# A decoder layer: setup work moved into other stages, a deviation by GpSimd's power, and new instruction orders

### Which function is being tuned?

```python
def layernorm(x):
    m, v = mean(x), var(x)
    return (x - m) / sqrt(v + 1e-5)

x = layernorm(x + self_attention(x))          # masked, softmax(q k / 4) v, then Wo
x = layernorm(x + cross_attention(x, ctx))    # per-head q, k, v of 16 x 16, then Wo
w1, w2 = round8(W_in), round8(W_out)          # 127 / max|w| per row or column
h = gelu(round16(x) @ w1 + b_in)              # 32767 / max|x| over the tensor
x = layernorm(x + round16(h) @ w2 + b_out)
```

### Which lines change?

The masks are made by GpSimd within the self-attention's block; VectorE, no longer GpSimd, sets the tiles of ones there, and TensorE waits for each only where it first uses it. The first feed-forward weight is loaded and rounded in the self-attention's first steps; the second is loaded at the self-attention's end and rounded at the head of the cross-attention's VectorE program. What stays at the head of the feed-forward is the peak, the turned copies and the gain; a Gelu there loads its table. In the cross-attention, Ln, Exp and the Newton step are replaced by one `pow` with -0.5 on GpSimd. All eight lists of words have a new order, as have SyncE's DMAs in both attentions.

```diff
-SELF_PE = """s q0 s s q1 e s e s e k0 e s e s k1 s s e wo e e pv e s s e e pv s e s pv s e e v nm pv"""
-SELF_ACT = """q0 e e e q1 e e k0 p2q k1 e e e e p2k e e e ln e e nm"""
-SELF_DVE = """s tb s q0 s norm s s q1 s s t2 s s k0 y k1 s s ta s s s xo v"""
-SELF_POOL = """resid m m m m m p3q m m m p3k m m neg"""
+SELF_PE = """s s q0 q1 s e s e k0 e s e s k1 s e s e wo e s s e e pv s e e s pv e s e s v e pv nm pv"""
+SELF_ACT = """q0 e q1 e e k0 e k1 p2q e e e p2k e e e e e e ln e nm"""
+SELF_DVE = """tb s s norm q0 s s q1 s s t2 k0 k1 s s s s y s s s s ta xo v"""
+SELF_POOL = """m m m m p3q m m m m p3k m m neg resid"""
...
# self-attention, SyncE: xb's load before xT's, nmT's before xo's store, and
+                    if whole_batch(a) == 1:
+                        ffn.load_w1(sp, ffn_in[0])
...
             run_thirds(sp, nb, step, -3)
+            ffn.load_w2(sp, ffn_in[1], ffn_in[2], ffn_in[3])
...
         @block.gpsimd
         def _(pool):
-            for i in range(3):
-                nc.gpsimd.memset(kst[i][srows:P, :, :], 1.0).then_inc(ones_set, 1)
-                pool.wait_ge(ones_set, 2 * i + 1)
-                nc.gpsimd.memset(v[i][:, :, :, dh:dh + 1], 1.0).then_inc(ones_set, 1)
-                pool.wait_ge(ones_set, 2 * i + 2)
+            n_made = make_masks(nc, pool, made, ident_f, ident_b, mask0, mask1, mask2, sq)
...
         @block.tensor
         def _(pe):
             pe.wait_ge(ready, n_const)
-            pe.wait_ge(ones_set, 6)
-            pe.wait_ge(banks_set, 2)
...
             def scores_max(b, u):
                 if u == 0:
+                    if whole_batch(b) == 0:
+                        pe.wait_ge(made, N_MADE)
...
         @block.vector
         def _(dve):
-            dve.wait_ge(ready, n_const)
-            dve.wait_ge(ones_set, 6)
             for i in range(2):
                 nc.vector.memset(o_bank[i][:], 0.0).then_inc(banks_set, 1)
+            for i in range(3):
+                nc.vector.memset(kst[i][srows:P, :, :], 1.0).then_inc(ones_set, 1)
+                nc.vector.memset(v[i][:, :, :, dh:dh + 1], 1.0).then_inc(ones_set, 1)
+            dve.wait_ge(ones_set, 6)
+            dve.wait_ge(ready, n_const)
...
+                if new is not None and whole_batch(new) == 0:
+                    ffn.round_w1(dve)
...
-CROSS_PE = """x s s x2t s e e s q e s s e wo s e s e v e pv e pv pv nm k pv"""
-CROSS_ACT = """k x p2k x2t e e q p2q e e e e e e ln nm xo"""
-CROSS_DVE = """tb k s s norm s s t2 q s s y s s bn v newton ta peak"""
-CROSS_POOL = """p3k p3q neg resid"""
+CROSS_PE = """x s s x2t s e e s q e s e s wo s s e e v pv e pv e pv nm pv k"""
+CROSS_ACT = """k x x2t p2k e e q e e p2q e e e e nm xo"""
+CROSS_DVE = """tb k s s norm s s t2 q s s y s s bn peak v shift ta"""
+CROSS_POOL = """p3k p3q neg rstd resid"""
...
# cross-attention, SyncE: xin's load first and cT's after the first key part,
# xo's store after the query parts, xT's store last; GpSimd:
+            nc.gpsimd.memset(power[:], -0.5).then_inc(ones_set, 1)
+            pool.wait_ge(ones_set, 7)
...
+                    elif kind == "rstd" and end is not None:
+                        lone_wait(pool, ready, n_const, (var_ready, end.count(1, 1)), (xo_ready, end.count(2, 0)))
+                        nc.gpsimd.tensor_tensor(rstd[:], var[:], power[:], ALU.pow).then_inc(rstd_ready, 1)
...
-                    elif kind == "ln" and end is not None:
-                        act.wait_ge(var_ready, end.count(1, 1))
-                        wait(act, rstd_ready, end.count(1, 0))
-                        nc.scalar.activation(rstd0[:], var[:], ACT.Ln).then_inc(rstd0_ready, 1)
-                        act.wait_ge(rstd0_ready, end.count(2, 1))
-                        nc.scalar.activation(rstd0[:], rstd0[:], ACT.Exp, scale=-0.5).then_inc(rstd0_ready, 1)
...
         @block.vector
         def _(dve):
+            for i in range(2):
+                nc.vector.memset(o_bank[i][:], 0.0).then_inc(banks_set, 1)
+            ffn.round_w2(dve)
             dve.wait_ge(ready, n_const)
             dve.wait_ge(ones_set, 6)
-            for i in range(2):
-                nc.vector.memset(o_bank[i][:], 0.0).then_inc(banks_set, 1)
...
-                    elif kind == "newton" and end is not None:
+                    elif kind == "shift" and end is not None:
                         o = end
-                        dve.wait_ge(rstd0_ready, o.count(2, 2))
-                        nc.vector.tensor_tensor(newton[:], var[:], rstd0[:], ALU.mult).then_inc(newton_step, 1)
-                        dve.wait_ge(newton_step, o.count(2, 1))
-                        nc.vector.scalar_tensor_tensor(newton[:], newton[:], -0.5, rstd0[:], ALU.mult, ALU.mult).then_inc(newton_step, 1)
-                        dve.wait_ge(newton_step, o.count(2, 2))
-                        wait(dve, xo_ready, o.count(2, 0))
-                        nc.vector.scalar_tensor_tensor(rstd[:], newton[:], 1.5, rstd0[:], ALU.add, ALU.mult).then_inc(rstd_ready, 1)
                         dve.wait_ge(rstd_ready, o.count(1, 1))
                         nc.vector.scalar_tensor_tensor(shift[:], mv[:, :, 0], -1.0, rstd[:], ALU.mult, ALU.mult).then_inc(shift_ready, 1)
```

More of the change, by code:

```diff
@@ L73, in count, with whole_batch @@
         return self.n * per_batch + k
+def whole_batch(b):
+    return b.n if isinstance(b.turn, int) else None
 def run_thirds(engine, n_batches, step, first=-2):
@@ L122, in unit, with self_attention @@
     return 1, 3 * (u - 8), min(3, 16 - 3 * (u - 8)), 164
-def self_attention(nc, nb, d, heads, xT_in, x_in, weights, x_out, ident_f, ident_b, mask0, mask1, mask2):
+def self_attention(nc, nb, d, heads, xT_in, x_in, weights, x_out, ident_f, ident_b, mask0, mask1, mask2, made, ffn, ffn_in):
     wqk, wv, wo, bqk, bv, bo = weights
@@ L238, in step @@
             def step(ahead, new, front, attend, end):
+                if attend is not None:
+                    t = attend
+                    lone_wait(sp, ready, n_const, (y_ready, t.count(1, -2)))
+                    sp.dma_start(xb[t.slot][:], x_in[t.n].rearrange("(t p) e -> p t e", p=P)).then_inc(xb_loaded[t.slot], 16)
                 if ahead is not None:
@@ L242, in step @@
                     sp.dma_start(xT[a.slot][:], xT_in[a.n].rearrange("k p c -> p k c")).then_inc(xT_loaded[a.slot], 16)
-                if attend is not None:
-                    lone_wait(sp, ready, n_const, (y_ready, attend.count(1, -2)))
-                    sp.dma_start(xb[attend.slot][:], x_in[attend.n].rearrange("(t p) e -> p t e", p=P)).then_inc(xb_loaded[attend.slot], 16)
+                    if whole_batch(a) == 1:
+                        ffn.load_w1(sp, ffn_in[0])
                 if new is not None:
                     b = new
-                    for i in range(2):
[L249 to L258, removed]
+                    lone_wait(sp, ready, n_const, (p1_ready, b.count(4, 2)), (st_done, b.count(units, -2 * units)))
+                    stack(b, 0, 0)
+                    lone_wait(sp, ready, n_const, (p2_ready, b.count(2, 1)))
+                    stack(b, 0, 1)
+                    lone_wait(sp, ready, n_const, (p3_ready, b.count(2, 1)))
+                    stack(b, 0, 2)
+                    lone_wait(sp, ready, n_const, (p1_ready, b.count(4, 4)))
+                    stack(b, 1, 0)
+                    lone_wait(sp, ready, n_const, (p2_ready, b.count(2, 2)))
+                    stack(b, 1, 1)
+                    lone_wait(sp, ready, n_const, (p3_ready, b.count(2, 2)))
+                    stack(b, 1, 2)
                 if front is not None:
@@ L366, in scores_exp @@
                 if e == 0:
+                    if whole_batch(b) == 0:
+                        pe.wait_ge(ones_set, 6)
+                        pe.wait_ge(banks_set, 2)
                     pe.wait_ge(nm_loaded[b.slot], (b.turn + 1) * 16)
@@ L587, in run_stages, with cross_attention @@
         whole(s)
-def cross_attention(nc, nb, skv, d, heads, x_in, cT_in, weights, x_out, xT_out, ident_f, ident_b, peak):
+def cross_attention(nc, nb, skv, d, heads, x_in, cT_in, weights, x_out, xT_out, ident_f, ident_b, peak, ffn):
     wq, wk, wv, wo, bqk, bv, bo = weights
@@ L631, in cross_attention @@
         var = sb("var", [P, qt])
-        rstd0 = sb("rstd0", [P, qt])
-        newton = sb("newton", [P, qt])
         rstd = sb("rstd", [P, qt])
+        power = sb("power", [P, qt])
         shift = sb("shift", [P, qt])
@@ L718, in step @@
                     place(b, 1, 0)
[L719 to L722, removed]
+                if ahead is not None:
+                    a = ahead
+                    lone_wait(sp, ready, n_const, (v_done, a.count(1, -2)))
+                    sp.dma_start(cT[a.slot][:], cT_in[a.n]).then_inc(c_loaded[a.slot], 16)
                 if new is not None:
@@ L743, in step @@
                                  nmT[:]).then_inc(nm_loaded[f.slot], 16)
+                if last is not None:
+                    o = last
```

(168 more changed lines are left out.)

85 lines of the change are left out of this document (12 added, 73 removed).

### Where does the old version spend its time?

How to read it: one execution, slowest core, us unless ns; L and a number is a source line. 1 busy time by engine, 2 the same in 40 slices (tenths; PEclk the granted TensorE clock), 3 DMA queues, 4 the chain that set the end, 5 groups by cost and what they waited for, 6 DMA issues and landing times. The chain is left out here.

```text
span 3130.6 us, 77290 instructions
## 1 busy us (share of the span) xinstructions
PE 2787.5 (89%) x21650; PEld 1950.6 (62%) x21714; DVE 2478.2 (79%) x5422; ACT 1720.1 (55%) x3331; POOL 1335.0 (43%) x2306
## 2 busy tenths in 40 slices
PE   4999999999999999995788888888884899899998
PEld 3666666666666666663566666665662344788887
DVE  2787787877877778784799999999996788577776
ACT  2454454544545445452577767777762688444444
POOL 4666665666656666563222223222220444112111
PEclk8999999999999999997899999999996899999999
DMA  5666767767667676662777778778772687555554
GB/s 85 112 112 111 112 111 112 111 111 112 111 110 111 111 111 109 113 107 60 131 154 151 153 153 153 151 154 155 151 145 64 238 305 295 195 188 181 201 185 144
DMA packets 377425, 444.53 MB, mean 142 GB/s; under 512 B 87440, under 2 KB 303632, under 8 KB 377360
## 3 DMA queue, kind: packets, MB, share of 16 engines
q1 hardware_dynamic: 377360, 443.73, 66.6%
HBM read 146.81 MB, written 117.44 MB: 84 GB/s over the span
## 5 line engine op out<-in xcount | busy, mean ns | idle before, releaser
L458 ACT ACTIVATE probs<-bank 128x512 f32<-128x512 f32 (+2 forms) x896 | 488.6, 569 | 418.1 <-PE bank L376 412.8
L503 DVE TENSOR_REDUCE negmax<-bank 128x2 f32<-128x512 f32 (+2 forms) x896 | 553.5, 645 | 154.4 <-PE bank L354 152.2
L1430 PE MATMUL bank_f<-w2q,hq 128*128 128x256 f32 x2048 | 443.7, 380 | 6.9 <-ACT hq L1445 6.9
L1430 PEld LDWEIGHTS bank_f<-w2q,hq 128*128 128x128 f32 x2048 | 390.1, 191 | 60.4 <-ACT hq L1445 7.2
L354 PE MATMUL bank<-kst,qst 96*128 96x256 bf16 (+1 forms) x2048 | 333.1, 253 | 58.0 <-DMA kst<-part2k 52.6
L302 POOL TENSOR_SCALAR_AFFINE_SELECT probs<-probs 124x438 f32<-124x438 f32 (+1 forms) x640 | 347.6, 543 | 78.5
L350 PE MATMUL bank<-mask,ident_b 128*128 128x512 bf16 (+2 forms) x832 | 307.1, 369 | 34.5 <-DVE negmax L503 16.5
L376 PE MATMUL bank<-qst,kst 99*128 99x256 bf16 (+1 forms) x2048 | 317.2, 254 | 3.6 <-DMA qst<-nmT 2.6
L986 DVE TENSOR_REDUCE negmax<-bank 128x4 f32<-128x480 f32 x512 | 311.8, 650 | 9.8 <-PE bank L802 8.8
L932 ACT ACTIVATE probs<-bank 120x512 f32<-120x512 f32 x512 | 284.1, 593 | 50.6 <-PE bank L813 47.0
L335 PE MATMUL bank<-xT,w_qk 128*128 128x260 f32 x1024 | 272.3, 389 | 23.3 <-DVE bank L479 23.1
(11 more groups left out here) (170 smaller groups left out, 5233.1 us busy)
## 6 DMA issues: line engine op xcount, KB each, us to landing
hidden_scratch<-hid SPq DMA_DIRECT2D x96, 512.0 KB, 2.7
back<-hidden_scratch SPq DMA_DIRECT2D x96, 512.0 KB, 5.2
x_scratch<-xo SPq DMA_DIRECT2D x128, 256.0 KB, 2.2
qst<-part0q SPq DMA_DIRECT2D x192, 130.0 KB, 3.9
kst<-part0k SPq DMA_DIRECT2D x192, 130.0 KB, 4.4
qst<-part0q SPq DMA_DIRECT2D x192, 128.0 KB, 3.8
xT<-in_xT SPq DMA_DIRECT2D x64, 260.0 KB, 2.8
qst<-part1q SPq DMA_DIRECT2D x128, 130.0 KB, 4.4
```

What stands on the lines that cost most here:

```text
L458: nc.scalar.activation(probs[u][:], e_bank[i % 2][:, 0:nh * cols], ACT.Exp, scale=float(dh) ** -0.5).then_inc(probs_ready, 1)
L503: nc.vector.tensor_reduce(negmax[:, t, h0:h0 + nh], s_bank[i % 2][:, 0:nh * cols].rearrange("p (h k) -> p h k", k=cols), AX.X, ALU.max, ne ...
L1430: last = nc.tensor.matmul(banks[2 + c.parity][:, t * d:(t + 1) * d], hq[j % 2][:, i, t * P:(t + 1) * P], w2q[:, 2 * j + i, :], start=(j + ...
```

### How fast was the old version?

| | us |
|---|---|
| median of 3 runs | 3126.82 |
| lowest and highest | 3124.90, 3129.56 |
| the profiled execution, its own time | 3132.34 |
| span of its profile | 3130.6 |

### What did the forecast say?

The prediction took TensorE to bound the self-attention and VectorE the cross-attention; 56 + 36 + 32 + 9 - 2 = 131 us, so 3127 becomes 2996 us, range 2945 to 3055.

### What happened to the run time?

Run time went down by 3.2%.

| | before | after |
|---|---|---|
| median of 3 runs, us | 3126.82 | 3026.17 |
| lowest and highest, us | 3124.90, 3129.56 | 3024.53, 3027.00 |
| ratio, 95% interval | | 0.9676 [0.9654, 0.9698] |
| span of the profiled execution, us | 3130.6 | 3024.5 |

The account below looks back on a forecast made before the run.

Parts of the forecast that it names:

- An order wins half of TensorE's idle time in the self-attention, 36 us.: Self-attention: a new order wins half of TensorE's idle time, 0.6 us over 60 batches, 36 us.
- the bound: Self-attention: an order can win at most TensorE's idle 74 of 1300 us, about 1.2 us of each batch.
- VectorE sets the cross-attention's pace, and 1.25 us of Newton steps go from it: 56 us.: Cross-attention: three Newton steps (1.25 us per batch) leave VectorE for GpSimd's power; 0.9 us over 62 batches, 56 us.
- busy sums of 12.0 and 12.8 us: Cross-attention: TensorE busy 654 of 740 us (12.0 us per 13.61 us batch), VectorE 696, so VectorE sets the pace.
- 32 us at the head of the feed-forward.: Feed-forward's head: weight loading and rounding leave it, about 5 us of setup stay, 32 us less.
- 14 us at the start, less 5 for rounding the first weight.: Start: spreading masks and ones over two engines wins some 14 us; rounding the first weights takes about 5 back.
- 2 us for the second weight.: Head of the cross-attention: rounding the second weights there costs about 2 us.

### Why the prediction came near the total with two of its terms wrong

The main cause of the measured 100.65 us is the self-attention's new order of instructions: put alone into the kernel before, these orders made it 79 us faster (3131.2 to 3052.0 us). The setup work that moved away from the head of the feed-forward gave 32 us and the start 9 us; the cross-attention took 16 us back.

- **"An order wins half of TensorE's idle time in the self-attention, 36 us."** The engine was right, the size was not: the period fell by 1.31 us per batch, 82.5 us in all. That is more even than the 1.2 us of idle time that the forecast had set as the bound. In traces that have every matmul, TensorE stood 42.1 of 900 us with the old lists, 1.0 us per batch, and 30.1 us of that at each batch's first scores, for the last part of the keys to land; with the new lists it stands 1.5 us, and none of it is for the keys. The other 0.3 us per batch came off TensorE's busy time, which fell from 20.5 to 20.2 us for the same matmuls; why it fell was not tried. Taking half of the idle time was a discount that no row gave a reason for.
- **Why the wait went.** It was not one word. The residual add moved from the head of GpSimd's list to its end won 19 us, with the wait for the keys at 36.2 us; the lists of TensorE, ScalarE and VectorE alone won 23 us, with that wait at 39.9 us; the keys' parts alone, one place earlier, cost 23 us, since ScalarE then held up the exponentials (29.0 us of new waits). Together with GpSimd's list and SyncE's order the three lists won 79 us, and the wait was 0.2 us. Rows show two things that differ. With the three lists alone, GpSimd stood 268.6 of 900 us for the add's load at the head of its list, and a batch's first mask then began 1.2 us after its exponentials were there (648.74 against 647.58 us); with all orders it began 0.1 us after (643.75 against 643.62). And the DMA of the last key part landed in 5.0 us instead of 5.6. How much each of the two is worth was not tried.
- **"VectorE sets the cross-attention's pace, and 1.25 us of Newton steps go from it: 56 us."** This step failed, and with the wrong sign: the period rose from 13.65 to 13.90 us, 16 us in all. First, most of the 1.25 us was not Newton work. The first of the three instructions took 827 ns on average; with GpSimd's residual add moved elsewhere in the kernel before it took 160. It had stood until that add ended, which a row of VectorE shows as busy time. When the Newton steps went, the next instruction with two inputs in SBUF, the shift, took the wait over: 1157 ns on average, 158 with the add moved. The power itself took 0.70 us on GpSimd and ended before VectorE came to the shift. On top of that, the new order put GpSimd's third key part beside VectorE's normalisation, whose two instructions rose from 422 to 560 ns on average. So of the 1.15 us of the three Newton instructions (827, 161 and 161 ns), the shift took back 1.00 and the normalisation 0.28.
- **Second, VectorE was not alone in setting the pace.** With the add moved in the new kernel the shift gave 1.06 us per batch back, and the period fell by 0.41 us only (3026 to 2997 us); TensorE's wait for the last query part grew from 34.5 to 48.6 us of 640, and VectorE began to wait for TensorE's scores, 17.8 us. That query part is made anew in each batch from projection to DMA, which takes 5.2 us to land. The forecast had compared busy sums of 12.0 and 12.8 us and left out this loop. That the loop holds the pace is read from these waits; no run shortened it.
- **What else the new order of the cross-attention costs** is read from rows and not settled by a run: VectorE now waits 24.0 of 640 us, 0.5 us per batch, for ScalarE's first key part, where before no such wait showed. It is not the long shift that causes it: with the add moved and the shift at 158 ns the wait is 24.1 us. In the rows, ScalarE's scaling of the output and then the key part start when the shift ends, at 1802.28 us; VectorE meanwhile has only two transposes to do, which end at 1803.50, because the peak (0.64 us), which stood between them before, now stands ahead of the shift; it goes on at 1804.02. The power and the new lists were not tried apart.
- **"32 us at the head of the feed-forward."** Right: from the last statistics of the cross-attention to the end took 743.3 us and then 711.3, and the setup itself 37.6 us and then 4.5.
- **"14 us at the start, less 5 for rounding the first weight."** The 9 us came out (9.1), its two parts did not, so the 9 was in part luck: TensorE's first matmul came only 10.8 us earlier, because it then stood until 12.30 us for the load of x to land and no longer for the ones; and the rounding cost nothing there: it ran from 21.8 to 30.0 us, while TensorE waited until 32.4 for the first keys to land.
- **"2 us for the second weight."** 1.5 us.

The total lay near the forecast by luck: the self-attention's 46 us more and the cross-attention's 72 us less partly cancelled each other, and neither of the two large terms had its size right.

### What carries over to other kernels?

An instruction that takes 0.85 us where its neighbours of the same size on the same engine take 0.16 is probably waiting, though its row shows it as busy: lay the other engine's timeline beside it and see what ends at the same moment, before its time is counted as work that can be removed. Move the large instruction that holds it (here one word in a list, which won 29 us in the new kernel and 16 us in the old) rather than the small one that is held, and look again for what it holds at its new place. And before a term is sized by the busiest engine alone, look at the loop that feeds it: here a wait that ended last at a DMA's landing in every batch stayed when one list or three were changed, and went when all on its way were changed together.

### What did the runs show of the hardware?

- A VectorE instruction with two inputs in SBUF stood until GpSimd's add ended: 1217 ns in the median beside the add and 158 away from it. `peak`, a reduction with one input, took 0.69 us beside GpSimd's power, and 0.69 us in the last batch with GpSimd idle. With the add moved in the kernel after, GpSimd's third key part and VectorE's normalisation meet in almost every batch, and both stand: the second normalising instruction, which starts after the key part, took 864 ns in the median, against 419 in the kernel before, and the key part, which starts during the first one, 814 ns, against 639. The Trainium skill has this as a rule, in SBUF — State Buffer, section Who interferes with whom: a VectorE instruction with two SBUF inputs contends with a GpSimd instruction that reads SBUF, and the one that comes second blocks. The traces agree with that in both directions.
- GpSimd's power of 128x2 elements took 0.70 us, where its multiplication of 128x32 took 0.24.
- A memset of 32x4160 bf16 shows 3.52 us on VectorE and 3.56 on GpSimd. But each of VectorE's stands behind 0.92 us of idle time in which it waits for nothing that the trace shows: from the start of one to the start of the next, with a small memset between, it is 4.6 us on VectorE and 3.8 on GpSimd.
